# Decoder block on one core: shared experts ahead of the routed ones, accumulating scatters into the output, a re-spread recurrence

### What is the reference?

```python
def step(carry, xs):                      # recurrence over the 256 tokens
    r, state = carry
    qt, kt, vt = xs
    r = decay * r + kt * vt
    retained = (qt * r).reshape(B, D)
    inp = retained @ Wi.T + bi
    gate = jax.nn.sigmoid(inp @ Wg.T + bg)
    blended = gate * state + (1.0 - gate) * inp
    state = jnp.tanh(blended @ A.T + inp @ Bm.T)
    out = state @ Wo.T + bo
    return ((r, state), out)
...
logits = x @ gate_w.T                     # experts: best 2 of 8 for each token
scores = jax.nn.softmax(logits, axis=-1)
topk_w, topk_idx = jax.lax.top_k(scores, 2)
topk_w = topk_w / (topk_w.sum(-1, keepdims=True) + 1e-20)
... # at most 1280 tokens for one expert, in the order of tokens
eo = (silu(x @ we_gate) * (x @ we_up)) @ we_down       # for each expert
y = sum over experts of eo * weight
sh = silu(x @ ws_gate.T) * (x @ ws_up.T) @ ws_down.T   # shared expert, width 512
x = x + _L0_attn_ref(_layernorm(x), ...)
x = x + _L0_xattn_ref(_layernorm(x), ctx_1024, ctx_1024, ...)
x = x + _L0_ffn_ref(_layernorm(x), ...)
```

### What was edited?

1. Recurrence: the inputs `inp` and the matrices Bm and Wg are split into high and low fp32r halves. Bm times input is 12 fp32r products instead of four fp32 ones, the gate also 12 instead of four. The low half of the input is made by subtracting the high one in PSUM with a product by minus the identity. The table that places these products in a turn's steps is new; the output's transposes are split over two steps.
2. The experts are one program for all engines. All 16 shared batches come first; routing's VectorE operations are placed between those of the first two batches, with the two best found by two maxima instead of counted ranks. Results of the shared batches and the residual are stored to the output pair by pair.
3. The expert rows are scattered straight into the output with an accumulating indirect transfer. The first waits for all output stores, and each expert's first waits for all of the expert before. The buffer `expert_out`, its zeroing and the combine program are gone.

```diff
-        with sp.Fori(0, NPICK // (P * 8)) as r:
-            sp.dma_start(expert_out.rearrange("(r p j) e -> p r j e", p=P, j=8)[:, r], zero_rows[:, :, 0:E]).then_inc(zero_stored, 16)
...
-                def sum_up(i, q, piece):
-                    n, k = piece // 2 % 2, piece % 2
...
-                    lhs, rhs = (bm_up, inp[q]) if piece < 4 else (a_half, rest[q])
...
+                def sum_inputs(i, q, c):
+                    if c == 0:
+                        pe.wait_ge(inp_lo_ready, i * 2 + 2)
+                    n, k, part = c // 6, c // 3 % 2, c % 3
+                    lhs, rhs = ((bm_hi, inp_hi[q]), (bm_lo, inp_hi[q]), (bm_hi, inp_lo[q]))[part]
+                    nc.tensor.matmul(acc[q][:, n].rearrange("p t b -> p (t b)"), lhs[:, k, n * P:(n + 1) * P], rhs[:, k, :], start=(c == 0), stop=False, skip_group_check=True)
...
+                def take_high(i, q, n):
...
+                    nc.tensor.matmul(in_i[:, n * W:(n + 1) * W], minus[:, :], inp_hi[q][:, n, :], start=False, stop=True, skip_group_check=True).then_inc(inp_taken, 1)
...
-                sums_in = {0: (0,), 2: (1,), 7: (2,), 8: (3,), 9: (4,), 11: (5,), 14: (6,), 15: (7,)}
+                inputs_in = {0: (0,), 2: (1,), 8: (2, 3), 9: (4, 5), 11: (6, 7), 12: (8, 9), 14: (10, 11)}
+                rest_in = {8: 0, 9: 1, 13: 2, 15: 3}
...
-                        if 10 <= t < 14 and here(n + 2):
-                            gate_sums(n + 2, q, (t - 10) // 2, t % 2)
+                        if 10 <= t < 13 and here(n + 2):
+                            gate_sums(n + 2, q, t - 10)
+                        if t == 10 and here(n + 2):
+                            for half in range(KB):
+                                take_high(n + 2, q, half)
...
-        route_and_share(nc, a, sb, sem, bank, rows_all, logits, slot, dispatched, shared, experts)
-        routed_experts(nc, sb, sem, bank, ident, dispatched, expert_out, experts, tok3, shared)
-        combine(nc, sb, sem, resid, expert_out, out, shared, tok3)
+        routing = route_and_share(...)
+        routed = routed_experts(...)
+        with nc.Block() as block:
+            @block.sync
+            def _(sp):
+                routing.sync(sp)
+                for i in range(0, B - 2, 2):
+                    routing.store(sp, i)
+                routed.sync(sp)
...
+            @block.tensor
+            def _(pe):
+                routing.tensor(pe)
+                routed.tensor(pe)
...
+    def store(sp, i):
+        view = out.rearrange("b (i k t) e -> t b i k e", k=SB, t=TT)
+        sp.wait_ge(shared.added, i + 2)
+        for t in range(TT):
+            sp.dma_start(view[t][:, i:i + 2], resid[t * B:(t + 1) * B, i:i + 2]).then_inc(stored, 16)
...
+    def sync(sp):
+        def run(turn, more):
             for j in range(PAIR):
+                g = turn * PAIR + j
+                if isinstance(turn, int) and turn == 0 and j == 2:
+                    routing.store(sp, B - 2)
+                if not (isinstance(turn, int) and turn == 0 and j < 2):
+                    sp.wait_ge(xt_done, g - 1)
+                sp.dma_start(xd[j % 2][:, :, :], rows[:, g]).then_inc(x_loaded[j % 2], 16)
...
+        def send(turn, j):
+            pool.wait_ge(y_ready, turn * (PAIR * 2) + (j * 2 + 2))
+            if j % ECH == 0:
+                if isinstance(turn, int) and turn == 0 and j == 0:
+                    pool.wait_ge(routing.stored, 16 * (B // 2) * TT)
+                else:
+                    for b in range(ECH):
+                        pool.wait_ge(sent[b], turn * 64 + j // ECH * 32)
+            pool.sem_inc(waited, 1)
+            for k in range(2):
+                nc.gpsimd.indirect_dma_start(out=rows_out, out_offset=bass.IndirectOffsetOnAxis(beside[:, j, k, 1:2].bitcast(U32), 0),
+                                             in_=yo[j % ECH][:, k, :], in_offset=None, compute_op=ALU.add,
+                                             bounds_check=NT * P - 1, oob_is_err=False).then_inc(sent[j % ECH], 16)
```

More of the change, by code:

```diff
@@ L707, in recurrence @@
         inp = [sb(f"inp{q}", [P, KB, W]) for q in range(2)]
+        inp_hi, inp_lo = ([sb(f"inp{part}{q}", [P, KB, W], F32R) for q in range(2)] for part in ("_hi", "_lo"))
+        wg_hi, wg_lo, bm_hi, bm_lo = (sb(name, [P, KB, E], F32R) for name in ("wg_hi", "wg_lo", "bm_hi", "bm_lo"))
         gate = [sb(f"gate{q}", [P, KB, T, B]) for q in range(2)]
@@ L977, in turn @@
                         if t == 8 and here(n + 2):
-                            inputs(n + 2, q)
+                            inputs_high(n + 2, q)
+                        if t == 9 and here(n + 2):
+                            inputs(q)
+                        if t in (10, 11) and here(n + 2):
+                            inputs_low(n + 2, q, t - 10)
                         if t == 14 and here(n + 2):
@@ L1032, in turn_in, with turn_out @@
                     last.then_inc(xqt_done, 1)
-                def turn_out(i):
-                    pe.wait_ge(xf_ready, i * 2 + 2)
-                    if later(i):
+                def turn_out(i, s):
+                    pe.wait_ge(xf_ready, i * 2 + (s + 1))
+                    if later(i) and s == 0:
                         pe.wait_ge(xt_ready, i * 2)
                     for k in range(KB):
-                        for s in range(SB):
-                            last = nc.tensor.transpose(out_t[:, k * W + s * P:k * W + (s + 1) * P], xf[:, s, k * P:(k + 1) * P], ident[:, :])
+                        last = nc.tensor.transpose(out_t[:, k * W + s * P:k * W + (s + 1) * P], xf[:, s, k * P:(k + 1) * P], ident[:, :])
                     last.then_inc(xft_done, 1)
@@ L1185, in hidden_high, with gated @@
         nc.scalar.activation(flat(hid_hi[q][h][:, :, :]), flat(h_all[h][:, :, :]), ACT.Copy).then_inc(hid_hi_ready, 1)
-    def hidden(dve, i, q, h, between):
-        between()
+    def gated(dve, i, h):
         tile = flat(h_all[h][:, :, :])
@@ L1218, in act_turn, with dve_turn @@
         hidden_high(act, i, q, 1, early)
[L1220 to L1224, removed]
+    def dve_turn(dve, i, q, last=False):
+        gated(dve, i, 0)
+        hidden_low(dve, i, q, 0)
         if not last:
             x_low(dve, i + 1)
[L1227 to L1230, removed]
+        gated(dve, i, 1)
+        hidden_low(dve, i, q, 1)
+        add(dve, i - 1)
     shared = Stages()
     shared.pe_turn, shared.act_turn, shared.dve_turn = pe_turn, act_turn, dve_turn
-    shared.down, shared.add, shared.added = down, add, added
-    shared.hid_hi, shared.hid_lo = hid_hi, hid_lo
+    shared.gate_up, shared.down, shared.x_high, shared.x_low = gate_up, down, x_high, x_low
+    shared.gated, shared.hidden_low, shared.add, shared.added = gated, hidden_low, add, added
+    shared.hid_hi, shared.hid_lo, shared.x_hi, shared.x_lo = hid_hi, hid_lo, x_hi, x_lo
     return shared
@@ L1246, in hold @@
         held.append([{name: sb(f"expert_{name}{part}{len(held)}", [P, KB, E], F32R) for name in ("gate", "up", "down")} for part in ("_hi", "_lo")])
-    hold(sb)
+    for _ in range(2):
+        hold(sb)
     raw = [{"gate": w["ws_gate_t"][:, :, q * E:(q + 1) * E], "up": w["ws_up_t"][:, :, q * E:(q + 1) * E],
@@ new lines, in route_and_share, with per_token, over_tiles, over_experts @@
+def route_and_share(nc, a, sb, sem, bank, rows_all, logits, slot, dispatched, resid, out, w, shared, experts):
+    spare = [w[name][:, k, :] for name in ("wi_t", "wg_t", "a_t", "bm_t", "wxo_t") for k in range(KB)]
+    def per_token(part):
+        return spare[part].rearrange("p (t e) -> p t e", e=NEXP)
+    expo, prob, keep, weight, place, tmp = (per_token(part) for part in range(6))
+    onehot = [per_token(6 + k) for k in range(2)]
+    cum = spare[8]
+    total = sb("total", [P, NT])
+    top = sb("top", [P, NT])
+    best = [sb(f"best{k}", [P, NT]) for k in range(2)]
+    slot_f = sb("slot_f", [P, NT])
+    picked = sb("picked", [P, NEXP * NT], BF16)
+    masks_f = sb("masks_f", [P, 3, P])
+    masks = sb("masks", [P, 3, P], BF16)
+    restart = sb("restart", [P, NEXP * NT], BF16)
+    upto = sb("upto_bf", [P, NEXP * NT], BF16)
+    total_bf = sb("total_bf", [P, NEXP * NT], BF16)
+    per_expert = sb("per_expert", [P, 2, NEXP])
+    dest0 = sb("dest0", [P, NT])
+    beside = rows_all[:, :, E:ROW].rearrange("p n (e c) -> p n e c", c=2)
+    row_weight, row_dest = beside[:, :, :, 0], beside[:, :, :, 1].bitcast(U32)
+    loaded, fixed, step, masks_ready = sem("route_loaded"), sem("route_fixed"), sem("route_steps"), sem("masks_ready")
+    exp_done, counted, routed, sent, stored = sem("exp_done"), sem("counted"), sem("routed"), sem("sent"), sem("out_stored")
+    def over_tiles(row):
+        return row.rearrange("p (o e) -> p o e", o=1).broadcast_to([P, NT, NEXP])
+    def over_experts(col):
+        return col.rearrange("p (t o) -> p t o", o=1).broadcast_to([P, NT, NEXP])
+    def by_expert(row):
+        return row.rearrange("p (e t) -> p e t", e=NEXP)
+    def by_tile(row):
```

(118 more changed lines are left out.)

691 lines of the change are left out of this document (262 added, 429 removed).

### What did one profiled run look like?

The page is one execution under the profiler, slowest core; times in us unless marked ns, Lnnn a source line. Parts: engine busy times, 40 slices in busy tenths (PEclk is TensorE's granted clock), DMA queues, the critical chain, the costliest instruction groups (busy, mean ns, idle before and its releaser), DMA issues. The chain is left out here.

```text
span 1007.1 us, 24792 instructions
## 1 busy us (share of the span) xinstructions
PE 895.4 (89%) x8969; PEld 780.6 (78%) x8969; DVE 648.3 (64%) x1920; ACT 389.5 (39%) x925; POOL 336.4 (33%) x401
## 2 busy tenths in 40 slices
PE   1759999999999999999999971799799999997796
PEld 1647777777777887888888761699799999996796
DVE  5537878887646677777776647566546656663495
ACT  1434666666222333333333220233244555553131
POOL 4113443344401001001001002677526666664310
PEclk8888999999989999999999865799989999998799
DMA  5299910000110100100100002222244444431673
GB/s 154 84 291 424 386 42 21 21 21 11 63 33 2 44 23 24 42 21 21 35 18 13 18 17 82 84 108 108 77 116 129 137 131 136 136 96 47 223 221 57
DMA packets 80909, 93.62 MB, mean 93 GB/s; under 512 B 19382, under 2 KB 72909, under 8 KB 79566
## 3 DMA queue, kind: packets, MB, share of 16 engines
q1 hardware_dynamic: 71012, 66.52, 21.7%
q0 software_dynamic: 9216, 25.71, 7.1%
q10 hardware_dynamic: 618, 0.54, 0.3%
HBM read 43.32 MB, written 47.32 MB: 90 GB/s over the span
## 5 line engine op out<-in xcount | busy, mean ns | idle before, releaser
L1058 PEld LDWEIGHTS bank<-blend_hi,a_part 128*128 128x128 f16 x3072 | 106.8, 97 | 57.2 <-DVE blend_hi L876 46.8
L967 ACT ACTIVATE state<-bank 128x32 f32<-128x32 f32 x256 | 50.5, 197 | 209.4 <-PE bank L1058 206.4
L1058 PE MATMUL bank<-blend_hi,a_part 128*128 128x16 f16 x3072 | 116.7, 170 | 8.5 <-DVE blend_hi L876 8.5
L1509 POOL DMA_INDIRECT expert_out<-tok,slot_beside x80 | 82.8, 1035 | 78.9 <-ACT tok L1607 59.7
L876 DVE TENSOR_TENSOR blend_hi<-gate,state 128x32 f16<-128x32 f32 x256 | 49.2, 192 | 87.0 <-ACT state L967 86.6
L796 POOL TENSOR_SCALAR ve_in<-mv_in 128x2 f32<-128x2 f32 x16 | 3.5, 217 | 233.4 <-DVE mv_in L835 233.4
L1363 POOL DMA_INDIRECT dispatched<-tok,slot_rank x64 | 64.5, 1007 | 29.1 <-issue 29.1
L1058 PE MATMUL bank<-blend_lo,a_part 128*128 128x16 f16 x1024 | 64.2, 171 | 0.0
L879 DVE TENSOR_TENSOR blend_lo<-blend,blend_hi 128x32 f16<-128x32 f32 x256 | 49.1, 192 | 8.9
L607 PE MATMUL bank<-fwd,xn 128*128 128x256 f32 x128 | 34.0, 413 | 22.4 <-DVE xn L460 22.4
L342 POOL TENSOR_TENSOR ctx_sq<-tok 128x512 f32 (+1 forms) x16 | 16.6, 1039 | 105.3 <-DVE sums_all L531 78.9
(11 more groups left out here) (272 smaller groups left out, 2787.6 us busy)
## 6 DMA issues: line engine op xcount, KB each, us to landing
dispatched<-zeros SPq DMA_DIRECT2D x10, 1088.0 KB, 17.0
tok<-dispatched SPq DMA_DIRECT2D x40, 256.0 KB
expert_out<-zeros SPq DMA_DIRECT2D x8, 1024.0 KB, 10.5
tok<-expert_out POOLq DMA_DIRECT2D x16, 512.0 KB, 8.4
resid<-in_x SPq DMA_DIRECT2D x16, 256.0 KB, 2.7
tok<-in_ctx_t SPq DMA_DIRECT2D x2, 2048.0 KB, 11.6
x_after_attention<-resid SPq DMA_DIRECT2D x16, 256.0 KB, 2.1
resid<-x_after_attention SPq DMA_DIRECT2D x16, 256.0 KB, 2.7
```

What stands on the lines that cost most here:

```text
L967: nc.scalar.activation(state[q][:, :, t, :], acc[q][:, :, t, :], ACT.Tanh, scale=1.0 / (A_UP * UP)).then_inc(tanh_done, 1)
L1058: last = nc.tensor.matmul(acc[q][:, m, t, :], a_part[i][:, k, m * P:(m + 1) * P], operand[:, k, :], start=False, stop=False, skip_group_ch ...
L1509: nc.gpsimd.indirect_dma_start(out=expert_out, out_offset=bass.IndirectOffsetOnAxis(beside[:, j, k, 1:2].bitcast(U32), 0), in_=yo[j % ECH] ...
```

### What were the times without the change?

| what | us |
| --- | --- |
| median of three runs (lowest to highest) | 1006.42 (1004.58 to 1006.85) |
| the profiled execution's own time | 1008.93 |
| its span | 1007.1 |
| TensorE busy | 895.4 |
| VectorE busy | 648.3 |
| ScalarE busy | 389.5 |
| GpSimd busy | 336.4 |
| first recurrence step starts | 290.62 |
| first shared batch's matmul starts | 635.19 |

### What was expected?

TensorE was taken to bound both changed stages. Old start of shared batches 613 us, minus 11 (recurrence), plus 324 (batches and groups), 12 (start), 11 (slot-load waits) and 8 (end) gave 957 us, range 940 to 978.

### What happened to the run time?

The edit saved 3.0% of the run time.

The changed kernel takes 976.36 us (975.62 to 976.55, four runs), the one before on the same chip 1006.21 us: a ratio of 0.9704 with a 95% interval from 0.9688 to 0.9721. That is 30 us less; 957 us was forecast, in a range of 940 to 978.

What follows compares the result with a forecast made beforehand.

Steps and rivals of the forecast that it cites:

- Recurrence 11 us shorter: Recurrence: fewer, spread TensorE products remove the longer steps, 0.7 us less per turn, 11 us over 16 turns.
- TensorE's first batch starts with routing, and loses 12 us at the start: Start of shared batches: one batch at half clock rate loses 8 us, waits for routing 4 us.
- Stores ahead of slot loads in SyncE's queue cost 11 us: Hand-over to slot groups: last two store pairs delay the third group's load about 8 us, the first about 3 us.
- The last scatter replaces the last store: End of kernel: 6 us as before plus 2 us for issuing the last two scatters.
- The rival: Experts' slot groups: slow accumulating scatters make a group take 7 us instead of 4.7, 1049 us total; chance of slower 0.07.
- the hand-over: From shared batches to slot groups: TensorE waits 11 us for slot loads queued behind stores on SyncE.
- the batches and groups themselves: TensorE after the recurrence: 16 shared batches and 40 slot groups at 425 matmuls in 50 us, 136 + 188 = 324 us.

### Why the prediction held in its range, and where 19 us were lost

957 us was forecast, in a range of 940 to 978, and 976.4 us was measured: 30 us less than the kernel before, where 49 us less was expected. The time lies 1.6 us inside the upper end of the range, so the forecast held narrowly, and one of its terms came out by luck.

The main cause of the measured gain is that TensorE works while VectorE routes. Before, its first shared batch started 23.8 us after routing's first operation, after the change 1.8 us. With the routing operations put back in front of the batches and all else left, the kernel took 988.5 us instead of 976.4 us, and the experts' stage 386.5 us instead of 371.2 us: 12 us of the 30 by the medians, 15 us by the stage. About 7 us more come from the recurrence (333.6 to 336.5 us in six traces with the new one, 341.9 and 343.0 us in two with the old). The rest, as the traces show it and no run isolated, is the combine program that is gone: TensorE's 12.7 us of idle time at its start fell away. With routing put back in front, the time from first to last matmul was 23.5 us shorter than before; the overlap gives 9.8 us of that back in the batches, and 13.8 us are left. Against that stand 11.2 us more after the last matmul.

Step by step:

- *Recurrence 11 us shorter.* It was about 7 us. Spreading the products did what was said for one turn (19.14 to 18.42 us, 0.7 us forecast). But the forecast counted 16 such turns, and the first and the last gained 0.1 us each, so that from first to last tanh 9.2 us went. The step also missed the lead-in: the first tanh comes 2.6 us later after its program's start. About 1.4 us of that is the split of the input into halves, now a chain of ScalarE and TensorE work: in the two turns ahead of the loop the way from the input to the gate's tanh takes 3.9 us instead of 3.0 and 3.5 us. About 0.9 us comes ahead of it, where two operations of VectorE take 2.62 instead of 1.56 us while GpSimd subtracts the weights' high halves; no run isolated that.
- *TensorE's first batch starts with routing, and loses 12 us at the start: 8 us by a low clock, 4 us by waits.* The sum is right by luck, its parts are not. From 605.13 to 650 us TensorE ran 280 matmuls, which at 0.118 us each are 33 us of 45 us: 12 us lost. Its waits for VectorE in that time are 6.3 us, which leaves under 6 us for the granted clock (0.72 from 604 to 625 us). And not all was clock and routing: GpSimd's splitting of weights beside it stretched VectorE's operations. With the splits of the first weights put behind GpSimd's dispatching scatters the stage took 4.4 us less.
- *Stores ahead of slot loads in SyncE's queue cost 11 us.* That the loads stand behind the stores is right. With the loads moved ahead, the stage took 7.0 us less, and first to last matmul 8.3 us less. The price was misread: the 15.2 us that the row of before gives for 16 stores hold two bursts of 3.6 us and a wait of 8 us between them; after the change eight take 3.6 to 4.7 us. And the step had no term for the wait of the last pair's stores for their rows, in which the queue stands still for 6.8 us with the third group's load behind them. Of the loss 6.5 us were TensorE's waits and the rest a clock of 0.77 behind them. Before, TensorE had waited 5.8 us for slot rows too.
- *The last scatter replaces the last store: 8 us after the last matmul, 6 us of before and 2 us for two scatters.* This step failed, and it is half of the 19 us. The sum had no price for the adding form of the scatter on GpSimd. It holds GpSimd 1.57 us where the plain one takes about 1.0 us; ten of them with the gaps (18.7 us) and the split of the next expert's weights take 24.5 to 25.2 us, TensorE needs 23.6 us, and GpSimd ends 7.2 us behind. About 2 us of this lag are the wait of the last expert's first scatter for the expert before to land. From the last matmul's end to the end it took 17.7 us. With scatters that do not add, the stage fell by 4.9 us; with the split cut to 16 columns and the adding scatters left as they are, by 6.5 us; neither left a backlog. With the split cut, 11.3 us remained behind the last matmul, so the 8 us were also 3 us too few for the two scatters and what follows them.
- *The rival: a group takes 7 us because adding scatters are slow.* It did not come, since TensorE's groups kept to 4.72 us. But its subject was the right one: the adding scatters became the limit, as a lag that shows only at the end, where nothing is left to cover it.

By terms, with the span of 974.5 us against 957 us: the first batch started 3 us later than forecast, from there to the last matmul it took 4.7 us more, and the end 9.7 us more. The other 1.9 us is measured time outside the span, which the sum left out. Within the 4.7 us the hand-over cost about 3 us less than forecast, and the batches and groups themselves about 7 us more: the batches ran 419 matmuls in 50 us where 425 was assumed, and in the last 12 us, with only the last group left, TensorE ran 70 matmuls, 3.6 us short of its rate.

The Trainium skill's page "DMA: Bandwidth & Descriptors", section "SWDGE vs HWDGE vs iDMA", says that a transfer that accumulates must be issued from GpSimd. No run here shows that it could or could not go elsewhere; what the trace shows is the price of it on GpSimd, 1.57 us for 128 rows.

### What carries over to other kernels?

A stage that is bound by one engine for 300 us gains most where that engine stands still: look for other work without dependence on what it waits for, and put it there. When work is moved onto an engine that was idle half of the time, add up its new load for one period of the loop and compare it with the period of the limiting engine; a surplus of 1 us per expert is invisible in the loop and comes due at the end. And look at the order of issue in a shared queue: a load that the next stage needs should stand ahead of stores that nothing waits for yet, above all where those stores must themselves wait. Before a row that groups many transfers is used as a price, look at it in shorter windows: half of the row used here was waiting.

### What did the runs show of the hardware that was not expected?

- The adding form of an indirect scatter of 128 rows of 1 KB holds GpSimd 1.57 us, the plain form to the same rows 1.015 us.
- VectorE's operations with two operands in SBUF take longer while GpSimd casts and subtracts: 1.75 instead of 0.69 us, 1.19 instead of 0.69 us, 0.82 instead of 0.42 us. With routing laid out in front of the batches one of them took 1.42 instead of 0.42 us. A reduction with one operand (0.42 us at 618.08 us) and an operation with one operand in PSUM (0.69 us at 618.99 us) keep their length beside the same work. But with routing in front a cast and an addition of a constant, with one operand each, took 1.28 instead of 0.29 us and 1.18 instead of 0.18 us. The Trainium skill's page "SBUF — State Buffer", section "SBUF: two separate sides", says that GpSimd and VectorE share a pair of ports under an exclusive lock, which a VectorE operation with two SBUF operands or in a two-port mode needs and whose loser waits. The trace agrees with these numbers for operations with two operands; no row shows an operation's mode.
- The part ahead of the recurrence differed by up to 2.5 us between profiled executions of the same instructions (265.2 to 267.7 us), and the new recurrence by 2.9 us (333.6 to 336.5 us). No run says why.
